# Attention over graph edges: weighing the gathered values in two instructions of four tiles per group, where four instructions of two tiles stood

## The edit

`weigh` takes four tiles in one instruction, and a step issues two of them in place of four. The first stands where the weighing of tiles 0 and 1 stood, before `take_lasts`; the second where that of tiles 4 and 5 stood, behind `add(0)`. The calls behind `take_lasts` and behind `key(1)` are gone, and `sum_tile` waits at tiles 0 and 4 alone.

```diff
             def weigh(s, u):
-                pair = kv[:, s.slot, 2 * u:2 * u + 2]
+                pair = kv[:, s.slot, 4 * u:4 * u + 4]
                 values = pair[:, :, DH:DH + DIM].rearrange("p t (h d) -> p t h d", h=H)
                 if u == 0:
                     dve.wait_ge(exp_done, s.g + 1)
-                nc.vector.tensor_tensor(values, values, pair[:, :, DH + DIM:].unsqueeze(3).to_broadcast([P, 2, H, DV]), ALU.mult).then_inc(weighted, 1)
+                nc.vector.tensor_tensor(values, values, pair[:, :, DH + DIM:].unsqueeze(3).to_broadcast([P, 4, H, DV]), ALU.mult).then_inc(weighted, 1)
...
                 if top:
                     take_lasts(m)
                 if total:
-                    weigh(s, 1)
                     block_of += four_blocks(s, 1)
                     rescale(s, block_of[0])
                 if score:
                     key(i, 0)
                 if total:
                     add(s, block_of, 0)
-                    weigh(s, 2)
+                    weigh(s, 1)
                 if score:
                     ask(i, 0)
                 if total:
                     add(s, block_of, 1)
                 if score:
                     key(i, 1)
-                if total:
-                    weigh(s, 3)
                 if score:
                     ask(i, 1)
...
             def sum_tile(s, t):
-                if t % 2 == 0:
-                    pe.wait_ge(weighted, 4 * s.g + t // 2 + 1)
+                if t % 4 == 0:
+                    pe.wait_ge(weighted, 2 * s.g + t // 4 + 1)
```

## The program it belongs to

```python
qe = q[s] * SCALE + (edge_attr @ Wq_rpe + bq_rpe).reshape(e, H, D)      # H = 16 heads, D = 8
ke = k[t] + (edge_attr @ Wk_rpe + bk_rpe).reshape(e, H, D)
compat = jnp.einsum('ehd,ehd->eh', qe, ke)
attn = _segment_softmax(compat, s, n)             # over the edges of one source node
msg = (v[t] * attn[..., None]).reshape(e, DIM)    # DIM = 256 values, 16 for each head
out = jax.ops.segment_sum(msg, s, num_segments=n)
```

## The kernel as it stood

| what | value |
|---|---|
| median of 3 runs | 7616.68 us (7610.0 to 7623.52) |
| the profiled execution's own time, and its span | 7605.62 us, 7603.9 us |
| busy share of the span: TensorE, VectorE, ScalarE, GpSimd | 85%, 76%, 57%, 62% |
| 4100 to 4800 us, inside the attention: TensorE busy, VectorE busy | 649.25 us, 600.04 us of 700 |
| granted TensorE clock in the same stretch | 0.98 |
| L934 `weigh`: instructions, busy, mean of one | 832, 567.3 us, 682 ns |
| L1084 `sum_tile`: idle time of TensorE just before it, of that put down to L934 | 108.2 us, 93.3 us |

### Its profile

How to read it: one execution, slowest core, us unless ns; L and a number is a source line. 1 busy time by engine, 2 the same in 40 slices (tenths; PEclk the granted TensorE clock), 3 DMA queues, 4 the chain that set the end, 5 groups by cost and what they waited for, 6 DMA issues and landing times. The chain is left out here.

```text
span 7603.9 us, 191897 instructions
## 1 busy us (share of the span) xinstructions
PE 6479.2 (85%) x43010; PEld 4790.9 (63%) x43011; DVE 5773.0 (76%) x21621; ACT 4299.1 (57%) x12722; POOL 4702.8 (62%) x4700
## 2 busy tenths in 40 slices
PE   5777777777776999999999999997899999999995
PEld 4565655556555777777777777777455555555553
DVE  9877777777766888888888888887666666666665
ACT  0233333333334666656666666664777777777776
POOL 0477777777774666656666656660666666666661
PEclk7778777777777999999999999996899999999997
DMA  4111111111114556555655655674100010000112
GB/s 150 29 38 38 38 38 38 39 38 38 38 36 128 167 163 169 166 159 166 169 164 165 168 160 165 168 156 86 16 13 14 13 14 14 14 14 13 14 14 70
DMA packets 642670, 627.70 MB, mean 83 GB/s; under 512 B 179097, under 2 KB 558080, under 8 KB 642433
## 3 DMA queue, kind: packets, MB, share of 16 engines
q0 software_dynamic: 203136, 355.24, 19.3%
q1 hardware_dynamic: 411072, 244.55, 11.4%
q10 hardware_dynamic: 28224, 25.70, 1.0%
HBM read 535.05 MB, written 89.91 MB: 82 GB/s over the span
## 5 line engine op out<-in xcount | busy, mean ns | idle before, releaser
L801 POOL DMA_INDIRECT attend_kv<-kv_dram,attend_rec x1664 | 1720.3, 1034 | 1137.5 <-PE attend_sum_ps L1084 632.1
L1453 POOL DMA_INDIRECT diffuse_far<-stalks_dram,diffuse_rec x1456 | 1438.1, 988 | 856.0 <-issue 437.0
L592 POOL DMA_INDIRECT records_dram<-sort_rec,sort_row x1564 | 1540.8, 985 | 524.6 <-issue 467.0
L1582 PE MATMUL diffuse_flow_ps<-diffuse_placed,diffuse_dst_hot 128*128 128x392 f32 x3328 | 1554.9, 575 | 12.5 <-DVE diffuse_placed L1534 11.8
L1084 PE MATMUL attend_sum_ps<-attend_kv,attend_hot 128*128 128x272 f32 x3328 | 1114.9, 421 | 108.2 <-DVE attend_kv L934 93.3
L577 ACT ACTIVATE sort_table<-sort_table_ps 128x98 f32<-128x98 f32 x1568 | 399.6, 255 | 1311.7 <-PE sort_table_ps L536 1226.8
L1534 DVE SCALAR_TENSOR_TENSOR diffuse_placed<-all_row,diffuse_of,diffuse_differs 128x392 f32<-128x392 f32 x1664 | 1017.0, 622 | 0.1
L500 PE MATMUL sort_other_ps<-all_ident,sort_src_f 128*128 128x128 f32 x1568 | 581.6, 371 | 453.0 <-DVE sort_junk_r L459 442.0
L955 DVE TENSOR_TENSOR all_sums<-all_sums,attend_sum_ps 128x272 f32 x1664 | 721.2, 433 | 243.0 <-PE attend_sum_ps L1084 235.0
L539 PE MATMUL sort_first_ps<-sort_table,sort_hot_pT 128*128 128x98 f32 x3136 | 870.1, 368 | 0.0
L539 PEld LDWEIGHTS sort_first_ps<-sort_table,sort_hot_pT 128*128 128x128 f32 x3136 | 636.2, 251 | 112.3 <-issue 29.3
(11 more groups left out here) (232 smaller groups left out, 14543.8 us busy)
## 6 DMA issues: line engine op xcount, KB each, us to landing
attend_q<-queries_dram SPq DMA_DIRECT2D x1664, 64.0 KB
attend_kv<-kv_dram,attend_rec POOLq DMA_INDIRECT x1664
records_dram<-count_blank SPq DMA_DIRECT2D x32, 806.0 KB, 17.8
attend_rec<-records_dram SPq DMA_DIRECT2D x208, 124.0 KB, 3.2
diffuse_rec<-records_dram SPq DMA_DIRECT2D x208, 124.0 KB
records_dram<-sort_rec,sort_row POOLq DMA_INDIRECT x1564
diffuse_far<-stalks_dram,diffuse_rec POOLq DMA_INDIRECT x1456
kv_dram<-sort_kv ACTq DMA_DIRECT2D x98, 192.0 KB
```

The source lines that it names most:

```text
L592: nc.gpsimd.indirect_dma_start(rec_dram[:, :], bass.IndirectOffsetOnAxis(ap=row[0:parts, h, j:j + 1], axis=0), rec[0:parts, h, j], None).t ...
L801: nc.gpsimd.indirect_dma_start(kv[:, turn.slot, t, 0:DH + DIM], None, kv_dram[:, :], bass.IndirectOffsetOnAxis(ap=rec[:, turn.slot, t, DST ...
L1453: nc.gpsimd.indirect_dma_start(far[:, turn.slot, t], None, stalks_dram[:, :], bass.IndirectOffsetOnAxis(ap=rec[:, turn.slot, t, DST:DST + ...
L1582: nc.tensor.matmul(flow_ps[:, :, :], dst_hot[:, turn.slot, t], placed[:, t], start=False, stop=False).then_inc(tile_into, 1)
```

## Timing with the edit

New time over old: 1.0097, so slower.

The changed kernel takes 7692.15 us (median of four runs, 7685.25 to 7696.32) against 7614.58 us before (four runs): 77.6 us more, a ratio of 1.0097 with a 95% interval of 1.0076 to 1.0119 (the two medians alone give 1.0102). The profiled execution has a span of 7687.1 us against 7603.9 us, 83.2 us more. All of that lies in the attention: from the first to the last scan of `run` (L959, once a step) it took 5162.5 - 2360.2 = 2802.3 us before and 5246.2 - 2360.7 = 2885.5 us after, again 83.2 us more.

The account below looks back on a forecast made before the run. TensorE was taken to bound the step: first sum 0.35 us later, 0.1 us back at tile 2, 0.54 us at the loop's turn, averaging 0.25 to 0.35 us; 0.28 x 208 = 58 us, likeliest 7675 us, range 7628 to 7705 us.

Parts of the forecast that it names:

- TensorE sets the pace, VectorE waits: In the attention TensorE runs nearly without gaps in its own order; VectorE waits 0.65 us a step before adding tile 3.
- The price of an instruction: On VectorE a weighing of 1024 elements takes 1.22 us; two save 0.29 us of durations, some 0.13 us of its time.
- The plain step: In an attention step away from where the walk's loop turns over, tile 0's sum starts later; average over steps 0.25 to 0.35 us.
- A first sum 0.35 us later: On TensorE, tile 0 begins some 0.35 us later, as the first weighing ends at 3508.62; later work queues behind it.
- 0.1 us given back at tile 2: On TensorE, tile 2 had waited a little for the add of tile 0, which gives back about 0.1 us.
- The loop's turn: Where the walk's loop turns over, TensorE already waits for the weighing, so the whole 0.54 us is added.
- The sum: Over the attention's steps, 0.28 us a step x 208 = 58 us added.
- The strongest way to the other side: VectorE's sequence binds the step; 0.13 us saved counts in full, 27 us, giving 7590 us; chance of over 0.2% faster 0.09.

## Review

### Why the prediction was right, and where its sum was off

**The main cause.** Weighing four tiles in one instruction makes the first weighing of a step end about half a microsecond later, and TensorE's first sum waits for it, with the turning of the last rows and of the records and the finding of the tops queued behind it, which the next maxima need. That accounts for all but some 7 us of the 77.6 us by which the kernel became slower, and some 30 us of it come by way of TensorE's clock. With the first half of the group weighed in twos again and the second half left merged, the kernel took 1.0001 times the time of before (0.9991 to 1.0011); with only the second half put back it took 1.0090 times (1.0068 to 1.0111). With no VectorE instruction changed and only the first sum's wait moved to the second weighing, it took 1.0176 times.

**TensorE sets the pace, VectorE waits.** The prediction said so, and it held. The step gets longer although VectorE's two weighings take 2.42 us where four took 2.73 us. The time saved on VectorE went into its waits for TensorE: the wait for the tops, ahead of `mark_absent`, rose from 32.1 to 82.9 us in 2300 us. The merged second half, which saves VectorE time and delays nothing that TensorE waits for, moved the time by nothing that can be measured.

**The price of an instruction.** 1.22 us was estimated from the reduction of the same 1024 elements; the weighing took 1.208 us. With the overlap of neighbours the prediction put the saving at 0.13 us of VectorE's time a step; counted from start to start it was 2.40 - 2.25 = 0.15 us.

**The plain step**, one that does not hold the late first sum of the loop's turn. A first sum 0.35 us later, 0.1 us given back at tile 2, 0.25 to 0.35 us a step on average were foretold. The first sum came 0.41 us later behind the last pair. From the first sum to the third it was 1.57 us where it had been 1.72 us, so 0.15 us came back there. Of the five plain steps of a turn (the loop takes six steps in each), four grew by 0.17 to 0.25 us, at or below the foot of what was foretold.

The fifth, the odd step three places behind the turn, grew by 0.44 us, from 12.89 to 13.33 us. In it VectorE's add of tile 7 waited 0.74 us, where it waited 0.46 us in the step before it. The kernel after, the sum of tile 7 on TensorE and its add on VectorE, in a plain step and in the odd one behind it:

```profile
4210.60 0.62 PE L1081 MATMUL attend_sum_ps<-attend_kv,attend_hot 128*128 128x272 f32 x2
4211.52 0.44 DVE L955 TENSOR_TENSOR all_sums<-all_sums,attend_sum_ps 128x272 f32 x1 [0.46 <-PE attend_sum_ps L1081]
...
4223.64 0.62 PE L1081 MATMUL attend_sum_ps<-attend_kv,attend_hot 128*128 128x272 f32 x2
4224.85 0.44 DVE L955 TENSOR_TENSOR all_sums<-all_sums,attend_sum_ps 128x272 f32 x1 [0.74 <-PE attend_sum_ps L1081]
```

Both sums begin 11.77 us behind the scan that opens their step (4198.83 and 4211.87 us), so the later add is not TensorE's lateness, although the trace puts the wait down to it. With only the wait moved and VectorE's instructions as before, the odd step grew by 0.50 us, no more than its neighbours. So about 0.2 us a turn, some 7 us in 32 turns, came with the changed VectorE instructions and not with the later sum; what held the add stays open.

**The loop's turn: the term that was wrong.** The prediction added the whole 0.54 us where the walk's loop goes round, once in six steps, as a mere later start. The step that holds this late first sum grew by 1.25 us, from 14.02 to 15.27 us. The later start is the small part of that. With 24 transposes that nobody reads filling TensorE's wait, the granted clock stayed at 1.00, and the step took 12.82 us in the kernel before and 12.98 us in the changed one: 0.16 us more, not 0.54. (In the ten turns of the kernel before in which the clock stayed up without the transposes, the step took 12.82 us as well.)

The other 1.09 us are TensorE's clock, for which the prediction had no term. At the turn TensorE had already waited 2.5 to 3.3 us for the first weighing, and behind that the granted clock fell to 0.50 (1.2 GHz) in 22 of 32 turns; the change made the wait 3.1 to 3.8 us, and it fell in all 32. A fall also cost more: the step stood about 1.7 us above its length at full clock before, and about 2.3 us after.

**The sum.** Between the two kernels with the wait filled the change costs 49.9 us (7621.14 against 7571.26 us), between the unfilled ones 77.6 us. So about 28 us come through the clock by these medians, 35 us by the lengths of the step (32 x 1.09). The prediction's 58 us, which had no clock in it, was 8 us too much for what it counted and 20 us too little for the whole. That the time still lay in the range is in part luck: the range was wide enough to take in a term that the sum did not have.

The Trainium skill's page "TensorE: Matmul & The Clock Gate", section "Part 1: The HAM clock gate", says that throttled is the default state and that activity releases the throttle, with 1.2 and 2.4 GHz as the two states; the granted clocks of 0.50 and 1.00 around the turn agree. The same section puts the penalty of the ramp from the slow state, as at a kernel's start, below 1% of a typical span for modelling. Here the fall came back in 22 of 32 turns of a loop, and filling the wait was worth 0.59% on the kernel before (ratio 0.9941): below 1%, yet as large as many a change.

**The strongest way to the other side.** That VectorE's sequence binds the step and 0.13 us a step are won did not happen: the kernel with only the second half merged has part of that saving, and its plain steps are 12.81 us, as before.

### What to carry to other kernels

When one engine works in order and another hands it pieces, the size of the first piece decides when it starts; merging pieces saves the producer's fixed cost and makes the consumer wait for the whole. Keep the first piece small. Merging only the later pieces, which are ready before they are asked for, cost nothing here but won nothing either (ratio 1.0001), since the engine that saved the time was not the one that set the pace; so look which engine's waits the saved time would go into. Where the consumer is TensorE and it already waits at some point, look at the granted clock behind that wait before pricing a longer one: here the slower matmuls behind it cost 1.09 us a turn and the later start 0.16 us.

### What the runs showed of the hardware

- The loop's turn costs VectorE 2.5 to 3.8 us ahead of its first instruction, once in six steps, in every kernel here; the trace names no releaser ("issue").
- The length of the idle time alone did not tell in the kernel before whether the clock would fall: behind 2.59 us at 3723 us it did (0.50 in the stretch from 3725 to 3727 us), behind 3.05 us at 3401 us it did not (1.00 throughout, and 12.82 us for the step behind it).
- Twenty-four transposes whose output nobody reads, in one step of six, made the kernel before 0.59% faster.
